# Second gate's transposes and products moved directly behind the scores of a slot; ScalarE's copies of them moved ahead of the exponentials

## The edit

On TensorE `gate2` moves from behind the swaps to ahead of the projections. On ScalarE `lift_gt` moves from behind the other copies to the head of the slot, ahead of the exponentials. On VectorE the copy of the gate's scores moves from the end of the slot to right behind the masked maximum. The order of the bank `p_a` follows: in a slot the gate comes ahead of the swaps.

```diff
 AX_ORD = {}
 for _u in range(0, END):
+    if _u in GT_SLOT:
+        AX_ORD[GT_SLOT[_u]] = len(AX_ORD)
     for _x in ROPE.get(_u, []):
         AX_ORD[_x] = len(AX_ORD)
-    if _u in GT_SLOT:
-        AX_ORD[GT_SLOT[_u]] = len(AX_ORD)
...
             if u in OT_SLOT:
                 turn_o(OT_SLOT[u])
+            if u in GT_SLOT:
+                gate2(GT_SLOT[u])
             for key in DENSE.get(u, []):
                 dense(key)
             for key in ROPE.get(u, []):
                 swap(key)
-            if u in GT_SLOT:
-                gate2(GT_SLOT[u])
             if 0 <= j < NP:
                 turn_p(j)
...
             if 0 <= j + 1 < NP:
                 masked_max(j + 1)
+            if u in GT_SLOT and GT_SLOT[u][0] == "gs":
+                n = GT_SLOT[u][1]
+                v.wait_ge(s_ax, AX_ORD[GT_SLOT[u]] + 1)
+                v.tensor_copy(sc_all[:, n * NE:(n + 1) * NE], p_a[:, 0:NE]).then_inc(s_axev, 1)
             if u in stat1_at:
...
                 norm_o(j - 1)
-            if u in GT_SLOT and GT_SLOT[u][0] == "gs":
-                n = GT_SLOT[u][1]
-                v.wait_ge(s_ax, AX_ORD[GT_SLOT[u]] + 1)
-                v.tensor_copy(sc_all[:, n * NE:(n + 1) * NE], p_a[:, 0:NE]).then_inc(s_axev, 1)
...
             j = u - MAIN0
+            if u in GT_SLOT:
+                lift_gt(GT_SLOT[u])
             if 0 <= j + 1 < NP:
                 exps(j + 1)
...
-            if u in GT_SLOT:
-                lift_gt(GT_SLOT[u])
             if 0 <= j < NP:
                 lift_p(j)
```

## The program it belongs to

```python
# x: (2, 8192, 1024)
x = x + 0.5 * ffn(layernorm(x), gate_w, expert_w)      # phase 1
x = x + attn(layernorm(x), Wqkv, Wout, bout)           # phase 2
x = x + 0.5 * ffn(layernorm(x), gate_w, expert_w)      # phase 3
return x

def ffn(x, gate_w, expert_w):                 # 8 experts, each row takes one
    scores = einsum('bsh,eh->bse', x, gate_w)           # the gate
    onehot = one_hot(argmax(scores, -1), 8)
    expert_out = einsum('bsh,efh->bsef', x, expert_w)
    return x + einsum('bsef,bse->bsf', expert_out, onehot)

def attn(x, Wqkv, Wout, bout):                # 16 heads of 64, rotary, window of 128 to either side
    q, k, v = split(x @ Wqkv); q, k = rope(q), rope(k)
    attn = softmax(q @ k.T / 8 + band_bias)
    return (attn @ v) @ Wout + bout
```

## Where the time went without the edit

| what | value |
|---|---|
| time, median of 3 runs | 1033.08 us (1033.01 to 1037.78) |
| profiled execution, its own time | 1043.83 us |
| its span, slowest core (core 0) | 1042.3 us |
| spans of the eight cores | 1026.8 to 1042.3 us |
| mean granted TensorE clock, core 0 | 0.851 |
| TensorE matmul busy | 718.0 us (69%) |
| VectorE busy | 526.4 us (51%) |
| ScalarE busy | 480.6 us (46%) |
| GpSimd busy | 327.1 us (31%) |
| TensorE's share of the chain that ended last | 49% |

### Its profile

The page is one execution under the profiler, slowest core; times in us unless marked ns, Lnnn a source line. Parts: engine busy times, 40 slices in busy tenths (PEclk is TensorE's granted clock), DMA queues, the critical chain, the costliest instruction groups (busy, mean ns, idle before and its releaser), DMA issues.

```text
span 1042.3 us, 18283 instructions; the slowest of 8 cores (1026.8 to 1042.3 us)
## 1 busy us (share of the span) xinstructions
PE 718.0 (69%) x4968; PEld 402.5 (39%) x5048; DVE 526.4 (51%) x1377; ACT 480.6 (46%) x782; POOL 327.1 (31%) x319
## 2 busy tenths in 40 slices
PE   5820149995003978788888888888887777708996
PEld 2100124442001444454444554445555555504553
DVE  0041236782004367666566666665655454257874
ACT  0000135562004445666665666656655475306762
POOL 1043125774200143322312322122211110065884
PEclk9955569998556999999998999989988886658999
DMA  8999993743899222359873685201111087174741
GB/s 255 244 169 176 194 214 105 236 152 71 155 159 196 81 42 42 90 94 140 134 119 52 117 135 120 62 6 37 47 42 42 5 271 258 54 269 159 237 145 42
DMA packets 36797, 134.60 MB, mean 129 GB/s; under 512 B 7264, under 2 KB 15072, under 8 KB 31456
## 3 DMA queue, kind: packets, MB, share of 16 engines
q0 software_dynamic: 25904, 79.62, 39.0%
q1 hardware_dynamic: 10800, 53.82, 16.0%
HBM read 157.95 MB, written 50.33 MB: 200 GB/s over the span
## 4 chain that ended last, share of the span: by engine, by line
PE 49%; DMA 18%; DVE 13%; issue 10%; ACT 4%; POOL 3%; POOLq 2%; DVEq 1%; SPq 0%; ACTq 0%
PE big L397 11%; PE p_d L558 10%; DMA xs<-x,idx 7%; PE p_d L543 6%; PE p_d L534 4%; DVE raw L858 4%; DMA msk<-biasq 4%; DMA xtg<-xt 3%; PE p_a L598 3%; PE p_t L500 3%; PE p_s L488 2%; PE big L461 2%; DMA x<-x 2%; PE p_a L594 2%; POOLq L1129 2%
## 5 line engine op out<-in xcount | busy, mean ns | idle before, releaser
L1159 POOL TENSOR_TENSOR t<-raw,rc 128x512 bf16<-128x512 bf16 (+2 forms) x80 | 81.7, 1024 | 427.2 <-ACT raw L991 415.0
L397 PE MATMUL big<-w,xTs 128*128 x745 | 179.5, 392 | 3.2 <-ACT xTs L944 1.2
L971 ACT ACTIVATE pp<-p_s,mxn 128x384 bf16<-128x384 f32 x256 | 140.4, 582 | 89.0 <-DVE mxn L808 87.0
L808 DVE CUSTOM_DVE_ANT_0 p_s<-p_s,msk 128x384 f32<-128x384 f32 x256 | 137.8, 580 | 60.6 <-PE p_s L488 59.8
L979 ACT COPY pT<-p_t 128x768 bf16<-128x768 bf16 x128 | 102.5, 801 | 70.5 <-PE p_t L500 68.6
L397 PEld LDWEIGHTS big<-w,xTs 128*128 128x128 bf16 x768 | 75.5, 100 | 87.7 <-issue 12.0
L769 DVE SCALAR_TENSOR_TENSOR xs<-big,xs 128x512 f32<-128x512 f32 x96 | 65.1, 690 | 36.0 <-PE big L397 29.4
L413 PE MATMUL ptx<-idb,xn 128*128 128x128 bf16 x384 | 32.5, 233 | 71.4 <-ACT xn L935 71.3
L858 DVE TENSOR_TENSOR raw<-p_a,rsn 128x512 bf16<-128x512 f32 (+2 forms) x80 | 48.6, 608 | 57.7 <-PE p_a L569 56.2
L919 ACT ACTIVATE lnv<-smv,epsc 128x1 f32<-128x1 f32 x48 | 14.2, 295 | 136.5 <-DVE smv L734 133.9
L1077 POOL TENSOR_SCALAR xs<-xs,sat,sbt 128x1024 f32<-128x1024 f32 x48 | 57.4, 1196 | 55.5 <-ACT xn L935 53.6
(11 more groups left out here) (116 smaller groups left out, 1127.2 us busy)
## 6 DMA issues: line engine op xcount, KB each, us to landing
w<-wexp POOLq DMA_DIRECT2D x16, 1024.0 KB, 44.2
wexp_bf<-wexp POOLq DMA_DIRECT2D x16, 1024.0 KB, 12.0
w<-wexp_bf SPq DMA_DIRECT2D x16, 1024.0 KB, 14.7
xtg<-xt SPq DMA_DIRECT2D x5, 2048.0 KB, 17.9
lx<-x SPq DMA_DIRECT2D x18, 512.0 KB, 7.0
x<-x SPq DMA_DIRECT2D x16, 512.0 KB, 5.4
x2d<-x SPq DMA_DIRECT2D x16, 512.0 KB, 3.1
wv<-wqkv POOLq DMA_DIRECT2D x2, 1024.0 KB, 14.4
```

The lines of the kernel that those rows point to most:

```text
L397: mm = t.matmul(dst, lhsT, w_k[p][k][:, bass.ds(v, 512)], start=k == 0, stop=k == KC - 1)
L808: v.tensor_tensor_reduce(sc, sc, edge, 1.0, -NEG, ALU.add, ALU.min, mxn[:, i:i + 1]).then_inc(s_mx, 1)
L971: s.activation(pp[j % 2][:, h * 384:(h + 1) * 384], p_s[:, h * 512: h * 512 + 384], AF.Exp, bias=mxn[:, i:i + 1], scale=-1.0).then_inc(s_e ...
L1159: g.tensor_tensor(t1[i % 3][:, 0:m * 128], raw[i % 4][:, 0:m * 128], rc[c % 2][:, f0:f0 + m * 128], ALU.mult).then_inc(s_t1, 1)
```

## Forecast, written ahead of the run

The prediction took TensorE to set the pace in the main slots, waiting mostly for bank p_a. Its terms summed as 1033 - 36 + 6 + 4 = 1007; it predicted 1008 us, between 997 and 1023.

## Measured

Run time went down by 3.2%.

The kernel with the change takes 1001.45 us (median of four runs, 999.20 to 1002.93); the kernel before takes 1034.38 us (median of its four runs, 1033.01 to 1037.78). The ratio is 0.9675, with a 95% interval of 0.9643 to 0.9707, so between 30 and 37 us are gone.

A forecast was written before the change was run, and what follows sets the result against it.

The forecast's parts named there:

- The main step: Main slots, TensorE: the gate's waits until VectorE's rotation has read the swap from p_a go, at most 36.2 us.
- The wait that was left: Main slots, TensorE: about 0.95 us of work hides most of the gate's 1.17 us wait; 6 us of wait remain.
- The swap's new wait for ScalarE's copy: Main slots, TensorE: the swap now waits for ScalarE's copy, and this passes under the projection; no size given.
- The cost of the delayed exponentials: Late slots without a projection: the next scores wait 0.85 us longer, over about five slots, 4 us.
- The size: Whole kernel: 1008 us predicted, with a chance of 0.88 for faster by over 0.5%.

## Review

### Why the prediction was right

**The main step held.** It was: TensorE sets the pace of the main slots, and most of what it waits for there is one PSUM bank, which the gate of the third phase shares with the rotary swaps; 36.2 us of waiting for VectorE to read the swap out of it (30.4 us before the gate's transposes, 5.8 us before its products) go when the gate stands directly behind the scores of the next slot. Measured after the change, these waits are 7.2 us (2.0 + 5.2). That this wait is the cause, and not the new place of the instructions, is shown by a run in which every engine kept its old order and the gate only wrote to another bank: 1000.72 us, 0.9642 of the kernel before, against 0.9675 for the change. There the gate stood idle for 5.8 us in all, in place of 38.8 us. TensorE's idle time in the main slots of one core (their length less TensorE's busy time) fell by 26.7 us with the change, from 98.0 to 71.3 us, and its busy time stayed at 441 us, so that on this core its clock (0.93 and 0.92 granted) has no part in the gain.

**The wait that was left** was put at 6 us, because TensorE has only about 0.95 us of other work between a swap and the next gate. It measured 7.2 us. More of it sits before the products (5.2 us) than before the transposes (2.0 us), which was not said.

**The swap's new wait for ScalarE's copy** was said to pass under the projection. It does: 0.8 us in all. It does so only because the copy stands ahead of the exponentials. With the copy put back behind the eviction of the projection, the swaps waited 35.0 us for it, TensorE's idle time was back at 100.5 us, and the kernel took 1.0217 times the time before; what made it slower than before is that the same matmuls were busy for 459.2 us in place of 441.7, at a lower clock. The two halves of the change are worth something only together: ScalarE's half alone, without TensorE's, made the kernel 5.8% slower, and the scores waited 47.3 us for the exponentials.

**The cost of the delayed exponentials** was put at 0.85 us in about five late slots without a projection, 4 us in all. The sum is as measured, since the scores' wait for the exponentials rose from 16.1 to 19.9 us, but the place is wrong, so this agreement is luck. In the last 112 us of the main slots, where the slots without a projection lie, it rose from 8.3 to 9.0 us only. One of the late slots, before and then after (the scores, the gate's transposes, and the next scores; start us, length us):

```profile
872.06 0.50 PE L488 MATMUL p_s<-kk,qq 64*128 64x384 bf16 x2 [0.98 <-ACT pp L971]
872.49 1.11 PE L594 MATMUL p_a<-cst_sb,x 128*128 128x128 f32 x4
...
874.67 0.51 PE L488 MATMUL p_s<-kk,qq 64*128 64x384 bf16 x2
```

```profile
845.66 0.34 PE L488 MATMUL p_s<-kk,qq 64*128 64x384 bf16 x2 [1.38 <-ACT pp L971]
845.93 0.71 PE L594 MATMUL p_a<-cst_sb,x 128*128 128x128 f32 x4
...
848.42 0.50 PE L488 MATMUL p_s<-kk,qq 64*128 64x384 bf16 x2 [0.80 <-ACT pp L971]
```

The wait of 0.80 us is there as forecast, yet the slot went from 2.61 to 2.76 us, by 0.15 us, because most of the wait only took the place of TensorE's own work: the transposes there ran in 0.71 us after and in 1.11 us before, and the granted clock over the slot was 0.64 after and 0.50, the lower level throughout, before. The rest of the 3.8 us lies in the earlier slots (7.8 to 10.9 us). Two runs speak against the delay of the exponentials as the main reason. With only the transposes moved, and ScalarE's copy ahead of the exponentials just the same, the scores waited 16.8 us; with the gate in another bank, and the exponentials still ahead of the copy, they waited 18.3 us. What makes the rise is open.

**The size.** The forecast was 1008 us, by a sum of 36 us less 6 and 4, a gain of 26 us; the measured gain is 33 us (1034.38 - 1001.45). The sum counts idle time of TensorE, and that fell by 26.7 us on the one core and by 28 us in the mean of the six cores whose records are complete (99.4 to 71.2 us). On those six cores busy time fell by 2 us as well (443.0 to 441.1 us), which was not in the sum. Over all eight cores the main slots became 31.1 us shorter in the mean (543.6 - 512.5). The few us between these numbers are not tied to a single wait.

### What to carry to other kernels

When an engine that sets the pace waits again and again for a buffer that two independent jobs share, count that wait in the stretch where it occurs: it is the gain to expect, less what the new place cannot hide. Either part the buffers or put work between the two uses; here the ratios of the two, 0.9642 and 0.9675, lie within the noise of each other. If the order is changed, look for the readers that have to move with the writer: here TensorE's order without ScalarE's, and ScalarE's without TensorE's, were each slower than no change. And look at the wait that comes next: while this one went, the scores' wait for the exponentials rose from 16.1 to 19.9 us.

### What the runs showed of the hardware that was not expected

Equal idle time did not mean an equal clock. The kernel before and the kernel with ScalarE's copy put back have nearly the same TensorE idle time in the main slots of one core (98.0 and 100.5 us), yet the granted clock was 0.93 in the one and 0.90 in the other (0.91 to 0.93 and 0.89 to 0.90 over all cores), and the same 3565 matmuls were busy for 441.7 and 459.2 us. With ScalarE's half alone it was 0.87 and 474.0 us, at 127.9 us of idle time. So an order that adds waits can cost more than their length. Putting ScalarE's copy back added 29.2 us of idle time to the kernel with the change, and 18.3 us of longer matmuls; moving ScalarE's copy alone added 29.9 us of idle time to the kernel before, and 32.3 us of longer matmuls. In the other direction nothing is sure: the change took 26.7 us of idle time away and kept its busy time (441.7 and 440.9 us, at 0.92), while the kernel with the gate in another bank, with 69.0 us of idle time left, was busy for 431.6 us, at 0.94.

The Trainium skill, TensorE: Matmul & The Clock Gate, section "A second HAM failure mode: psum-queue depth-cycling", tells of a bf16 kernel in which frequent short idle times between groups of matmuls make the clock swing between its two levels, 1.2 and 2.4 GHz. The clock of 0.87 at 127.9 us of idle time agrees with it. Why the kernel before, with as much idle time as the one with ScalarE's copy put back, kept 0.93 against 0.90 is shown by no run here and stays open.
